# A four-block transformer stack: preparing the shared experts' weights inside the second attention, and another order of work in the routing stage

## The diff under test

1. The rows of Sg, Su, Sd are loaded during the second attention, three DMA per round, into a tile of 8 rows each. In the last round GpSimd multiplies a row by 64 in place, ScalarE copies it to fp16, GpSimd subtracts: 24 pieces, one per key step, over units 0 and 1 of the four.
2. The first chunk's head outputs and reciprocals are loaded at the end of the attention (`ahead`), and `merge_route` starts on them at once.
3. In `merge_route`, ScalarE does "normal" of chunk i-1 before "shifted" of chunk i, GpSimd subtracts for XN before it adds the residual, and VectorE takes the second moments of chunk i-1 after the second of four quarters; ScalarE turns ahead of the high parts.

```diff
@@ attend_pairs, SP
+                def rows_in(r, i):
+                    sp.dma_start(kept[i][:, bass.ds(r, 1), :], rows[i][:, bass.ds(r, 1), :]).then_inc(s_kept, 16)
...
                 for u in range(SLOTS):
                     step(R - 1, u, SLOTS - 1 - u, True)
+                    for dst, src in ahead[u:u + 1] if u + 1 < SLOTS else ahead[u:]:
+                        sp.dma_start(dst, src).then_inc(s_ahead, 16)
@@ attend_pairs, GpSimd
-                with pool.Fori(0, R) as r:
+                def piece_low(i):
+                    kind, k = pieces[i][0]
+                    pool.wait_ge(s_piece, i + 1)
+                    nc.gpsimd.tensor_tensor(pieces[i][2], kept[kind][:, k, :], pieces[i][1], ALU.subtract
+                                            ).then_inc(s_rest, 1)
+
+                def piece_times(i):
+                    kind, k = pieces[i][0]
+                    nc.gpsimd.tensor_scalar(kept[kind][:, k, :], kept[kind][:, k, :], WS, None, ALU.mult
+                                            ).then_inc(s_times, 1)
+
+                with pool.Fori(0, R - 1) as r:
                     for u in range(SLOTS):
                         for n in range(NKEY):
                             if n in cut_of:
                                 cut(r, u, n)
+                if pieces:
+                    pool.wait_ge(s_kept, 16 * len(rows) * R)
+                    for i in range(3):
+                        piece_times(i)
+                for u in range(SLOTS):
+                    for n in range(NKEY):
+                        i = u * NKEY + n
+                        if n in cut_of:
+                            cut(R - 1, u, n)
+                        if i + 3 < len(pieces):
+                            piece_times(i + 3)
+                        if 1 <= i <= len(pieces):
+                            piece_low(i - 1)
@@ attend_pairs, ScalarE, after the exponentials of a step of the last round
+                        if final and u * NKEY + n < len(pieces):
+                            piece_high(u * NKEY + n)
@@ merge_route, SP
-                heads_in(0)
                 sp.dma_start(sm[:, :], SM[TOP:HEADS, LAST:N].rearrange("h (t n) -> h t n", n=SUMW)).then_inc(s_sm, 16)
                 sp.dma_start(bo[:, :], b_out.partition_broadcast(P)).then_inc(s_const, 16)
+                tokens_in(0)
                 heads_in(1)
-                tokens_in(0)
                 sp.dma_start(br[:, :], b_r.partition_broadcast(P)).then_inc(s_const, 16)
-                rows_in(0)
@@ merge_route, ScalarE
                     for k in range(KD):
+                        if valid(i - 3):
+                            turned(i - 3, k)
                         if valid(i + 1):
                             high(i + 1, k)
-                        if valid(i - 3):
-                            turned(i - 3, k)
-                    if valid(i):
-                        rows_high(i)
-                        shifted(i)
+                        if k == 2 and valid(i - 1):
+                            root2(i - 1)
                     if valid(i - 1):
                         normal(i - 1)
+                    if valid(i):
+                        shifted(i)
@@ merge_route, VectorE
                         if valid(i):
                             last = projected(i, t)
+                        if valid(i - 1) and t == 1:
+                            dve.wait_ge(s_X, i * TPC)
+                            for k in range(TPC):
+                                last2 = steps.did(nc.vector.bn_stats(st2[:, k, :], xr[:, (i - 1) % 2, k, :]))
+                            variance(last2, st2, tmp2, vb2, s_var2)
+                    if valid(i - 1):
+                        scale(i - 1, s_xf, s_sd2, sd2, rs2, tmp2, off2, s_rs2)
                     if valid(i):
                         variance(last, st, tmp, vb, s_var)
-                    if valid(i - 1):
-                        dve.wait_ge(s_X, i * TPC)
-                        for k in range(TPC):
-                            last = steps.did(nc.vector.bn_stats(st2[:, k, :], xr[:, (i - 1) % 2, k, :]))
-                    if valid(i):
                         scale(i, s_z, s_sd, sd, rs, tmp, off, s_rs)
-                    if valid(i - 1):
-                        variance(last, st2, tmp2, vb2, s_var2)
-                    if valid(i):
-                        for j in range(3):
-                            dve.wait_ge(s_wh, 3 * i + j + 1)
-                            nc.vector.scalar_tensor_tensor(WE[j][1][:, i, :], stage[:, j, :], WS, WE[j][0][:, i, :],
-                                                           ALU.mult, ALU.subtract).then_inc(s_wl, 1)
-                    if valid(i - 1):
-                        scale(i - 1, s_xf, s_sd2, sd2, rs2, tmp2, off2, s_rs2)
@@ merge_route, GpSimd
                     if valid(i + 1):
                         low(i + 1)
+                    c = i - 1
+                    if valid(c):
+                        for k in range(TPC):
+                            pool.wait_ge(s_hi2, c * TPC + k + 1)
+                            nc.gpsimd.tensor_tensor(xn[:, c % 3, k, 1, :], xf[:, k, :], xn[:, c % 3, k, 0, :],
+                                                    ALU.subtract).then_inc(s_lo2, 1)
                     if valid(i):
                         ...
                             nc.gpsimd.tensor_tensor(xr[:, i % 2, t, :], xr[:, i % 2, t, :], y[:, i % 2, t, :], ALU.add
                                                     ).then_inc(s_X, 1)
-                    c = i - 1
-                    if valid(c):
-                        ...
```

More of the change, by code:

```diff
@@ L454, in rows_at, with attend_pairs @@
     return [(2, per * (n - NKEY // 2) + i) for i in range(2 * per)]
-def attend_pairs(nc, tag, exact, scale, identf, identb, mask_qk, QK, V, OT, SM, RS, weights):
+def attend_pairs(nc, tag, exact, scale, identf, identb, mask_qk, QK, V, OT, SM, RS, weights, rows, pieces, ahead):
     DT = F16 if exact else BF16
@@ L482, in attend_pairs @@
         s_weight = [a_.sem(f"weight{i}") for i in range(len(weights))]
+        kept = [a_.sb(f"kept{i}", src.shape, F32) for i, src in enumerate(rows)]
+        s_kept = a_.sem("kept")
+        s_ahead = a_.sem("ahead")
+        s_times = a_.sem("piece_times")
+        s_piece = a_.sem("piece_high")
+        s_rest = a_.sem("piece_low")
         s_high = a_.sem("weight_high")
@@ L581, in _ @@
                                      ).then_inc(s_weight[u], 16)
+                    if u < len(rows):
+                        rows_in(0, u)
                 with sp.Fori(1, R - 1) as r:
@@ L584, in _ @@
                         step(r, u, 3, True)
+                        if u < len(rows):
+                            rows_in(r, u)
+                for u in range(len(rows)):
+                    rows_in(R - 1, u)
                 for u in range(SLOTS):
                     step(R - 1, u, SLOTS - 1 - u, True)
+                    for dst, src in ahead[u:u + 1] if u + 1 < SLOTS else ahead[u:]:
+                        sp.dma_start(dst, src).then_inc(s_ahead, 16)
                 store(R - 1, SLOTS - 1)
@@ L590, in _ @@
                 sp.wait_ge(s_rs, 16 * R)
+                if ahead:
+                    sp.wait_ge(s_ahead, 16 * len(ahead))
             @block.gpsimd
@@ L618, in _ @@
                                 cut(r, u, n)
+                if pieces:
[11 more added lines that the diff above has]
+                            piece_low(i - 1)
+                if pieces:
+                    pool.wait_ge(s_rest, len(pieces))
             @block.tensor
@@ L723, in put_out, with piece_high, step @@
                                          ).then_inc(s_of, 1)
-                def step(r, u, more):
+                def piece_high(i):
+                    kind, k = pieces[i][0]
+                    act.wait_ge(s_times, i + 1)
+                    nc.scalar.activation(pieces[i][1], kept[kind][:, k, :], ACT.Copy).then_inc(s_piece, 1)
+                def step(r, u, more, final=False):
                     for n in range(NKEY):
@@ L746, in _ @@
                         weight_high(u)
-                    step(R - 1, u, min(1, SLOTS - 1 - u))
+                    step(R - 1, u, min(1, SLOTS - 1 - u), True)
             @block.vector
@@ L1491, in _, with merge_route @@
                     rms(c, last)
-def merge_route(nc, tag, ident16, eps_col, OT, SM, RS, W, b_out, Wr, b_r, X2, shared, WE, lg, X3, XN, XT):
+def merge_route(nc, tag, ident16, eps_col, OT, SM, RS, W, b_out, Wr, b_r, X2, at, rb, lg, X3, XN, XT):
     SUMW = HEADS // 2 * SEQ // P
@@ L1507, in merge_route @@
         rc = a.sb("rc", [P, SUMW], F32)
-        at = a.sb("at", [P, 2, KD, CH], F32)
-        rb = a.sb("rb", [P, 2, KD, CH], F32)
+        at = [at, a.sb("at1", [P, KD, CH], F32)]
+        rb = [rb, a.sb("rb1", [P, KD, CH], F32)]
         hi = a.sb("hi", [P, 2, KD, CH], F16)
@@ L1516, in merge_route @@
         xT = a.sb("xT", [P, 2, 2, KD, CH], F16)
```

(36 more changed lines are left out.)

## The program it belongs to

```python
x = x + layernorm(attn0(layernorm(x)))      # 4 x 1024 tokens, width 512, 16 heads
x = x + layernorm(ffn0(layernorm(x)))       # FP4 weights, unpacked to float
x = x + layernorm(attn1(layernorm(x)))      # the second attention, causal, then @ Wo + bo
x = x + layernorm(moe(layernorm(x)))        # 64 experts, top 4, and 2 shared experts

def moe(flat):
    logits = flat @ Wr + router_bias
    ...                                     # top 4 of 64 experts, capacity 128 each
    hs = silu(einsum('nd,sdh->nsh', flat, Sg)) * einsum('nd,sdh->nsh', flat, Su)
    out = routed + einsum('nsh,shd->nd', hs, Sd)
```

## The kernel as it stood

| | before |
|---|---|
| median of 3 runs | 3299.18 us (3297.33 to 3302.53) |
| profiled execution, its time / its span | 3300.09 us / 3298.4 us |
| busy share of the span: PE / DVE / ACT / POOL | 86% / 62% / 44% / 28% |
| last output of the second attention leaves PSUM (ACT) | 2313.96 us |
| first load of `merge_route` issued | 2318.29 us |
| first product by Wo on PE | 2339.59 us |
| one round of `merge_route` (two stores of XN, issued at 2412.61 and 2436.28) | 23.67 us |
| one quarter of a round on DVE: multiply, eviction, moments (2412.82 to 2415.50) | 2.68 us |
| first matmul of `mixture` | 2559.51 us |

### One profiled run, no edit

One profiled execution on the slowest core, in us unless ns is written; L12 is line 12 of the kernel. 1 busy time (PEld: TensorE's weight loads), 2 busy tenths in 40 slices (PEclk: granted clock), 3 DMA queues, 4 the chain that ended last, 5 costly groups with the idle time before them and its releaser, 6 DMA issues. The chain is left out here.

```text
span 3298.4 us, 52329 instructions
## 1 busy us (share of the span) xinstructions
PE 2825.7 (86%) x16808; PEld 1302.6 (39%) x16808; DVE 2036.6 (62%) x4127; ACT 1444.9 (44%) x2102; POOL 936.8 (28%) x1108
## 2 busy tenths in 40 slices
PE   5668888867999999699979999999564999998798
PEld 2323333323444444244423333333233446665343
DVE  5668888854445554334256666665585676775885
ACT  3426666652222222143425555555366115764232
POOL 2421221222222333243411111111465003231762
PEclk7869999988999999899979999999787999999899
DMA  4222111121111110223242232221696206986632
GB/s 144 86 69 71 43 47 44 43 59 50 39 39 39 48 43 13 118 78 116 77 121 65 68 75 70 66 65 44 180 298 224 84 36 235 315 302 248 212 133 103
DMA packets 236778, 347.21 MB, mean 105 GB/s; under 512 B 97511, under 2 KB 131943, under 8 KB 228048
## 3 DMA queue, kind: packets, MB, share of 16 engines
q1 hardware_dynamic: 220256, 307.60, 30.2%
q0 software_dynamic: 15360, 30.26, 3.1%
q10 hardware_dynamic: 1008, 7.34, 0.6%
HBM read 242.78 MB, written 122.16 MB: 111 GB/s over the span
## 5 line engine op out<-in xcount | busy, mean ns | idle before, releaser
L756 DVE TENSOR_REDUCE b_mx<-b_pS 128x1 f32<-128x512 f32 (+3 forms) x1536 | 787.8, 552 | 271.0 <-PE b_pS L632 205.0
L714 ACT ACTIVATE b_pt<-b_pA 128x1024 bf16<-128x1024 f32 (+7 forms) x768 | 580.3, 808 | 521.1 <-PE b_pA L654 514.6
L632 PE MATMUL b_pS<-b_ks,b_qs 96*128 96x512 bf16 (+7 forms) x1536 | 488.4, 341 | 110.8 <-DVE b_mx L756 64.7
L611 POOL TENSOR_SCALAR_AFFINE_SELECT b_pt<-b_pt 128x256 bf16<-128x256 bf16 (+1 forms) x512 | 207.4, 417 | 961.3 <-ACT b_pt L714 961.2
L668 PE MATMUL b_pO<-b_pt,b_vt 128*33 128x512 f32 (+7 forms) x2304 | 384.7, 441 | 3.6 <-POOL b_pt L611 3.5
L654 PE MATMUL b_pA<-b_qs,b_ks 97*128 97x512 f16 (+7 forms) x1536 | 373.3, 329 | 2.0 <-ACT b_pt L714 2.0
L2152 PE MATMUL m_pG<-m_xT,we 128*128 128x512 f16 x1536 | 344.7, 381 | 9.3 <-DMA m_xT<-xnt 9.3
L1263 PE MATMUL d_pG<-d_xT,Wg 128*128 128x512 bf16 x1408 | 314.9, 383 | 20.3 <-DVE d_xT L1425 19.7
L632 PEld LDWEIGHTS b_pS<-b_ks,b_qs 96*128 96x128 bf16 (+1 forms) x1536 | 148.3, 97 | 458.0 <-DVE b_mx L756 339.5
L1275 PE MATMUL d_pY<-Wd,d_hT 128*128 128x512 f16 x1056 | 232.8, 379 | 5.0 <-POOL d_hT L1356 5.0
L636 PE MATMUL b_pS<-identb,mask_qk 128*128 128x128 bf16 x1024 | 229.9, 225 | 0.0
(11 more groups left out here) (281 smaller groups left out, 3888.3 us busy)
## 6 DMA issues: line engine op xcount, KB each, us to landing
qk<-a_qk SPq DMA_DIRECT2D x24, 1024.0 KB
b_qs<-qk SPq DMA_DIRECT2D x128, 128.0 KB, 2.7
b_ks<-qk SPq DMA_DIRECT2D x128, 128.0 KB, 3.1
ot<-b_ot SPq DMA_DIRECT2D x128, 128.0 KB
m_ws<-in_L_ffn_Wg SPq DMA_DIRECT2D x64, 256.0 KB, 4.2
m_ws<-in_L_ffn_Wu SPq DMA_DIRECT2D x64, 256.0 KB, 4.7
m_ws<-in_L_ffn_Wd SPq DMA_DIRECT2D x64, 256.0 KB, 5.7
yb<-m_ye SPq DMA_DIRECT2D x64, 256.0 KB, 3.4
```

What stands on the lines that cost most here:

```text
L611: nc.gpsimd.affine_select(out=diag, in_=diag, compare_op=ALU.is_ge, fill=0.0, base=0, pattern=[[0, 2], [1, P]], channel_multiplier=-1).the ...
L632: last = nc.tensor.matmul(pS[:, slot, 0:w], qs[u][0:KR, a, i * P:(i + 1) * P], ks[u][0:KR, a, half * CH:half * CH + w], start=True, stop=n ...
L714: nc.scalar.activation(pt[:, n % RINGP, :, 0:w], pA[:, n % 2, :, 0:w], ACT.Exp, scale=scale).then_inc(s_exp, 1)
L756: nc.vector.tensor_reduce(mx[:, half, a, i:i + 1], pS[:, (u * USES + idx) % 2, 0:w], AX.X, ALU.max).then_inc(s_mx, 1)
```

## A guess before measuring

TensorE paced the attention's last round until GpSimd's queue (54 us in 39) would bind; a loop through the new order would limit routing rounds. Attention +15, start -10, rounds -6, first rounds and drain +5: +4 us, so 3305 us, range 3290 to 3321.

## Timing with the edit

The edit hardly moved the run time (+0.18%).

Twelve runs of the changed kernel have a median of 3306.55 us (3301.57 to 3311.05), twelve of the kernel before 3299.96 us (3296.61 to 3304.65). The ratio is 1.0018 with a 95% interval of 1.0009 to 1.0026: the kernel is slower, by some 6 us. The forecast was 3305 us. The profiled execution took 3309.06 us, 9 us more than the profiled one of before (3300.09 us).

What follows compares the result with a forecast made beforehand.

Steps and rivals of the forecast that it cites:

- both of its halves: Whole kernel: attention's last round costs +15 us; routing stage gives -10 at the start, -6 in rounds, +5 back.
- the excess: Attention's last round, two units: GpSimd needs some 54 us in 39; nearly all of it, about 15 us, lands on the path.
- the multiply: GpSimd's multiply by 64 in the attention's last round: 0.7 to 0.8 us for 512, estimated from a 0.41 us cut.
- The gain of the stage: Routing stage: start gains 10 us, seven rounds some 6 us, first rounds and drain give back about 5.
- The start: Start of the routing stage: with one chunk already there, the second's loads should land some 10 us sooner.
- Rounds and drain: Routing stage: a round gains 0 to 2 us, some 6 in seven; first rounds and drain give back about 5.
- The loop through additions, moments, two quarters and subtractions: Routing rounds: the new order closes this loop at 23.2 us, or 21.5 if GpSimd is less disturbed by VectorE.
- the 5 us charged to the first rounds and the drain: Routing stage: first rounds and drain, where the old order had X earlier, give back about 5 us.
- The credit for the rounds: Routing rounds: VectorE loses the low parts, the new order's loop limits; 0 to 2 us a round, some 6 in seven.
- VectorE's 31.2 us: Routing stage: VectorE loses the low parts, 31.2 us in all, but a round gains only 0 to 2 us, not 4.
- The forecast's own sum of +4 us: Whole kernel: +15 - 10 - 6 + 5 = +4 us, so 3305 us, range 3290 to 3321.
- what binds in the attention: Attention's last round: TensorE sets the pace, 19.27 of 20 us; with the pieces GpSimd needs some 54 us in 39.

## Looking back

### Why the sum was right and both of its halves were too small

**The main cause of the slower kernel is GpSimd's queue in the attention's last round.** The 24 weight pieces and the cuts keep GpSimd busy 64.5 of 66.2 us in the two units that took TensorE 39.0 us before; the products with V wait behind them. The last round grew from 68.3 to 95.6 us, by 27.2 us, more than the 21.65 us that the routing stage gave back. With GpSimd's multiply left out, and the casts and loads kept, the round took 70.0 us and the kernel 3283.05 us, 0.56% less than the kernel before, timed beside it; with the pieces spread over four units, all work kept, 76.5 us and 3285.51 us, 0.47% less. The changed kernel took 3306.55 us, 0.18% more.

**The mechanism in the attention was forecast, its size was not.** The forecast was that GpSimd would need 54 us in 39 and that nearly all of the excess would land on the path, 15 us. The excess did land; the mis-sized term is the multiply, estimated at 0.7 to 0.8 us from a cut of half the size (0.41 us), and measured at 1.49 us. That alone is 24 x 0.74 = 18 us. With 1.49 us the same sum gives 24 x 2.65 + 6.6 = 70 us in 39, an excess of 31; 27 were paid, as 2.7 us of the first multiplies ran before the round's first landmark and the last subtraction after its second unit. Before the change the factor of 64 was part of VectorE's splitting instruction (`scalar_tensor_tensor` in the diff) and of ScalarE's cast, with no instruction of its own; no run tried to keep it so. No row of before held a one-input arithmetic instruction on GpSimd, and the cut was no stand-in. The Trainium skill, "GPSIMD Engine Reference", section 4.1, says that GpSimd is about two times slower than VectorE on two-input operations and "1-input is roughly line-rate". In this case the two-input half agrees: on 128x512, all fp32, GpSimd's addition took 1.28 us at the median and VectorE's multiply 0.69 us where nothing ran on GpSimd. The one-input half does not: GpSimd's one-input multiply (fp32 to fp32) took 1.49 us, longer than its two-input subtraction (fp32 and fp16 to fp16) at 1.16 us, and twice VectorE's one-input moments of the same size (0.69 us).

**The gain of the stage was forecast at 11 us and was 21.65 us.** Its parts, from the attention's last copy to the first matmul of `mixture`:

- The start, forecast at 10 us: up to the first moments of a quarter it took 33.5 us before and 24.1 us after. With the first heads loaded at the stage's start again it took 34.8 us, so the load ahead gave 9 to 11 us, as forecast.
- Rounds and drain, forecast at 6 us gained and 5 us given back: both gained, 8.7 us in the rounds (from the first to the last moments of a quarter 164.5 us before, 155.8 after) and 3.6 us in the drain (47.6 to 44.0). The loop through additions, moments, two quarters and subtractions is real: it took 21.4 us from one start of the additions to the next (2400.2 to 2421.6 us) where nothing else held it, against 23.2 forecast, or 21.5 with GpSimd less disturbed. The step that failed is the 5 us charged to the first rounds and the drain. With the old order put back and the weights still moved out, the drain took 45.7 and 45.8 us: about half of its gain is the weights' work that left VectorE, half the new order.
- The credit for the rounds went to the wrong part. With the old order back and the weights still moved out, the rounds took 152.1 us and the stage 221.7, both less than in the new order. What shortened the stage is work that left it and loads that came earlier; the new order is not a gain.

**VectorE's 31.2 us did not come back in full, as forecast.** In the old order, with the low parts gone, 245.55 - 221.7 = 23.8 us went, 9.6 of them at the start (33.5 to 23.9 us): about 14 of 31.2, and ScalarE's casts and the loads of the weights had gone as well. In that kernel VectorE still waits up to 3.2 us a round for the heads' reciprocals, so those loads are one thing that limits the rounds now. Whether earlier loads would shorten them wasn't tried.

**That the total came out is luck: two errors cancel.** 15 - 11 was forecast, 27 - 22 measured. The forecast's own sum of +4 us also stands at 3303 us from the 3299.2 us then known, not at the 3305 us that it names; both lie in its range. The reasoning was right on what binds in the attention. But the same sum without the multiply's cost (24 x 1.2 + 6.6 = 35 us of GpSimd's work in 39, so no cost in the attention) would have given a kernel 11 us faster than before; with the multiply left out it was 18 to 20 us faster.

### What to carry to other kernels

Before work is moved to an engine that idles, add up its queue in the very stretch where the work will stand, with a measured duration of the same instruction on the same engine: 24 pieces of 2.65 us fit in no 39 us, whatever the engine's share of the whole span (28% here). If consumers of that engine wait on it in order, spread the work over as long a stretch as there is; two units more were worth some 20 us here. And when a change has several parts, time them apart: loading the first heads ahead gave 9 to 11 us, the weights' pieces cost 27 in the attention, and the reordering gave none.

### What the runs showed of the hardware that was not expected

GpSimd's one-input multiply of 128x512 fp32 in place took 1.48 to 1.51 us in all 24 cases, against 1.16 us for the subtraction.

VectorE and GpSimd slowed each other in these traces where both worked on two inputs that lie in SBUF. VectorE's multiply of 128x512 fp32 (two inputs) in the routing stage of the changed kernel, without and with a GpSimd instruction beside it, and the instruction beside the second:

```profile
2409.76 0.69 DVE L1782 TENSOR_TENSOR c_at<-c_at,c_rb 128x512 f32<-128x512 f32 x1
...
2401.44 4.62 POOL L1859 TENSOR_TENSOR c_xr<-c_xr,c_y 128x512 f32<-128x512 f32 x3
...
2403.28 1.66 DVE L1782 TENSOR_TENSOR c_at<-c_at,c_rb 128x512 f32<-128x512 f32 x1
```

Of 28 such multiplies that have a row of their own in the timeline, the 8 with nothing on GpSimd took 0.68 or 0.69 us each; of the 20 others, 17 took 1.16 to 1.77 us. VectorE's moments of a tile of that size, one input, took 0.69 us in all 32 cases, those beside GpSimd's additions too. On GpSimd, four additions of 128x512 fp32 in a steady round took 6.40 us before, where VectorE's split of the weights (two inputs) ran beside them. In the same order of work with that split gone they took 4.95 us:

```profile
2434.90 4.95 POOL L1853 TENSOR_TENSOR c_xr<-c_xr,c_y 128x512 f32<-128x512 f32 x4 [6.14 <-ACT c_y L1737]
```

TensorE's granted clock fell from 1.00 to 0.84 and 0.80 in the two units where it was made to wait and was 1.00 again in the next; with the pieces spread it was 1.00 in the first two units and 0.90 to 0.95 in the last two.
